# More idle memsets on GpSimd, and another spread of the edge batches over the mixer's turns

## The chip, the cores and the metric

The kernel runs on one core of a Trainium2 chip. A core has five engines that work side by side and meet at semaphores: PE (TensorE: matmuls, with weight loads listed as PEld), DVE (VectorE), ACT (ScalarE), POOL (GpSimd) and SP (SyncE, which here only issues DMAs). 16 DMA engines move data. The metric is the time of one execution in microseconds; lower is better.

## The reference, cut to what matters

Two layers over a graph of 6250 nodes with 256 features and 100,000 edges. Each layer adds to `x` a graph part, which sums rows over the edges, and a dense part, which needs no edges, and then a feed-forward part.

```python
xn = _layernorm(x)
# layer 0, graph part: a weighted sum of the source rows of each node's edges
msgs = edge_vals[:, None] * xn[edge_src]
agg = segment_sum(msgs, edge_dst, num_segments=6250)
# layer 0, dense part ("mixer"): DEPTH = 4 times
x = x + _linear_attn(_layernorm(x), ...)
x = x + (gelu(_layernorm(x) @ W1[i] + b1[i]) @ W2[i] + b2[i])
# then a mixture of 8 experts; layer 1, graph part: softmax over each node's edges
v = leaky_relu(a1[row] + a2[col])
att = exp(v - m[row]) / s[row]
out = segment_sum(att[:, None] * h[col], row)
```

What the change touches is how the edge sums are fed and when they are taken. It changes none of the values.

## The kernel before, in words

The edges are sorted twice into buckets of 128 nodes, by destination (`sorted_dst`, for layer 0) and by source (`sorted_src`, for layer 1). A sort ends in a spread: 784 indirect DMAs on POOL, each of which writes 128 edge records to their places (lines 248 and following; `pool_spread_first`, `pool_spread_second`). The sorted edges are then read back, 128 at a time, by 880 indirect DMAs that gather the 128 source rows of 1 KB (`pool_gather`, L305). Eight gathers are a batch; there are NB = 110 batches. A batch is scaled by its edge weights on ACT (`act_scale`, L334, 8 instructions), matched with a one-hot matrix that DVE makes, and summed by 16 matmuls on PE (`pe_sum`, L345) in four units; DVE adds the sums up (L326).

The gathered rows lie in a ring of GR = 5 buffers: batch n may be gathered only when batch n - 5 has been summed.

After every four indirect DMAs, of every kind, POOL makes a pause: PAUSES memsets of a small tile, each waiting for the one before it.

```python
def pool_pause(self, pool):
    for _ in range(PAUSES):
        if self.pauses:
            pool.wait_ge(self.idled, self.pauses)
        self.nc.gpsimd.memset(self.idle[:, :], 0.0).then_inc(self.idled, 1)
```

The dense part of layer 0 runs in turns. `mixer_rows` makes four passes over 25 chunks of 250 nodes; a turn is one chunk, and passes 1 to 3 have a turn 25 more, which only attends. In passes 1 to 3 a turn holds the feed-forward of its chunk and the attention projections of the chunk before; in pass 4 the latter are missing. Each engine works through its instructions in the order in which they are written. Which batches PE sums in which turn is a fixed table, `works`: entry i of pass p lists them. ACT scales the batches of turn i + 1 already in turn i: the first after the gelu of the second of four quarters (`curve(p, m, 1)`), further ones after the third. The wait for the landing of the gathers (`act.wait_ge(self.landed[...])`) therefore stands in the middle of ACT's turn, ahead of the gelus that PE's down projection (`lower_part`, L1235) needs.

POOL's order is fixed too: the rest of the first spread (752 of the 784), then `pool_prepare` (the sorted records are loaded, the indices cast), then the 110 gathers, with pieces of the second spread between them. `share_of` says after which batch how many DMAs of the second spread stand. What is left of it follows beside the two next stages, `message` (80) and `experts` (the rest). The stage after those, which is called forward here, sums layer 1's messages: POOL gathers 110 batches again (L2048), from a ring of five buffers, with a pause after every four, and 100 of the steps stand in a loop over the 25 chunks, four to a chunk.

Of the kernel before, what the change touches and what calls it, by code (L numbers as in the profile page):

```python
# [21 lines left out]
NCH = N // CW  # L22
# [141 lines left out]
NB = 110  # L164
# [1 line left out]
ST = 2 * NPR  # L166
SLOTS = ST * P
FOUR = 4
PAUSES = 4
FAR = 64  # L170
ROWS2 = FAR + HB
MIDDLE = 56320
# [5 lines left out]
class Edges:  # L178
# [94 lines left out]
# [5 lines that stand above are left out]
            self.pauses += 1  # L278
# [1703 lines left out]
GR = 5  # L1982
# [1623 lines left out]
def network(nc, a, out_d, parts=None):  # L3606

    parts = parts or {}

    def dram(name, shape):  # L3610
        return parts.get(name) or nc.dram_tensor(name, shape, F32).ap()
    fm = [P, 2, N]
    c_d = {n: a[f"c_{n}"] for n in ("mean", "ident", "identb", "iota", "upper", "blocks1", "blocks2", "tri", "pick", "before")}
    xn_rows = dram("xn_rows", [N, D])
    orders = [[dram(f"sorted_{n}", [SLOTS, 3]), nc.dram_tensor(f"bucket_{n}", [NPR], I32).ap()] for n in ("dst", "src")]
    mix_rows, qT = dram("mix_rows", [N, D]), dram("qT0", fm)
    norm_d, u = dram("degree_norm", [NODES]), dram("u", fm)
    mixer, factors = nc.alloc_sbuf_tensor("mixer", [P, 2, D], F32), nc.alloc_sbuf_tensor("factors", [P, 4], F32)
    keep, sums, scratch = ExitStack(), ExitStack(), ExitStack()
    edges = Edges(nc, scratch, keep, sums, orders[0:2], xn_rows)  # L3620
    open_stage(nc, "open", a["x"], xn_rows, (a["dst"], a["src"]), a["edge_weight"], orders, edges, c_d)

    in_message = 80
    first, turns = NCH + 1 + 18, 3 * (NCH + 1) + NCH
    even = [(i + 1) * NB // (turns - first) - i * NB // (turns - first) for i in range(turns - first)]
    share = [0] * first + even + [0]
    plan = [list(range(e - k, e)) for e, k in zip(itertools.accumulate(share), share)]
    works = [None] + [plan[p * (NCH + 1):(p + 1) * (NCH + 1) + 1] + [[]] for p in range(4)]  # L3630
    share_of = {n: 2 * FOUR for n in range(GR - 1, NB - GR, 5)}
    until = dict(zip(sorted(share_of), itertools.accumulate(share_of[n] for n in sorted(share_of))))
    start = max(until.values())
    with nc.Block() as block:
        span = Span(nc, "mixer", block)

        @block.gpsimd
        def _(pool):
            edges.pool_spread_first(pool, EARLY_SPREAD, ET)
            edges.pool_prepare(pool)  # L3640
            for n in range(NB):
                edges.pool_gather(pool, n)
                if n in share_of:
                    edges.pool_spread_second(pool, until[n] - share_of[n], until[n])

        def of(name):
            return a[f"L0_mix_{name}"][0]
        attend_rows(nc, "attend0", span, edges, [[]] * (NCH + 1), xn_rows, qT, mixer, c_d, of("ln1_g"), of("ln1_b"), of("Wq"), of("Wk"), of("Wv"), of("Wo"), of("bo"))
        mixer_rows(nc, "mixer0", span, edges, works, xn_rows, mix_rows, qT, mixer, c_d, a)
    scratch.close()  # L3650
    g = {n: a[f"L0_gnn_{n}"] for n in ("eps_weight", "w1", "w2", "gamma1", "beta1", "gamma_h", "beta_h")}
    x2_rows, xn1_rows, h_rows, scores = dram("x2_rows", [N, D]), dram("xn1_rows", [N, D]), dram("h_rows", [N, D + 2]), dram("scores", [2, N])
    f = {n: a[f"L0_ffn_{n}"] for n in ("router_w", "w1", "b1", "w2", "b2")}
    with Phase(nc, "ahead") as ph:
        ahead = Ahead(ph, a["x"], xn_rows, mix_rows, c_d, f["router_w"], f["w1"], f["w2"], f["b1"], f["b2"])
        message_layer(nc, "message0", ahead, edges, xn_rows, u, norm_d, factors, c_d, g["eps_weight"], g["w1"], g["w2"],
                      g["gamma1"], g["beta1"], g["gamma_h"], g["beta_h"], (start, start + in_message))
        experts_project(nc, "experts", ahead, u, factors, x2_rows, xn1_rows, h_rows, f["w1"], f["w2"],
                        a["L1_gnn_W_layer"], a["L1_gnn_b_layer"], a["L1_gnn_w_a"], a["L1_gnn_b_a"], scores, edges, start + in_message)

    m = {n[7:]: v for n, v in a.items() if n.startswith("L1_mix_")}
    qT1, mix1_rows = dram("qT1", [32, 1, N]), dram("mix1_rows", [N, D])
    held, later = ExitStack(), ExitStack()
    ms = Messages(nc, held, later, edges, h_rows)
    with nc.Block() as block:
        span = Span(nc, "second", block)

        @block.gpsimd
        def _(pool):
            ms.pool_prepare(pool)  # L3670
            for n in range(NB):
                ms.pool_gather(pool, n)

        ready = ForwardAhead(nc, later, m["ln2_g"], m["ln2_b"], m["W1"], m["b1"], m["W2"], m["b2"])
        attend_low(nc, "attend1", span, ms, scores, ready, xn1_rows, qT1, mixer, c_d, m["ln1_g"], m["ln1_b"], m["Wx"], m["bx"], m["Wq"], m["Wk"], m["Wv"],
                   m["Wo"], m["bo"])
        forward_messages(nc, "forward1", span, ms, ready, 1, 32, xn1_rows, qT1, mixer, mix1_rows, c_d)
    later.close()


    m = {n[7:]: v for n, v in a.items() if n.startswith("L1_ffn_")}
    close_tokens(nc, "close", ms, out_d, mix1_rows, x2_rows, c_d, m["wr"], m["br"], m["w1"], m["b1"], m["w2"], m["b2"])
    held.close()
    sums.close()
    keep.close()
# [80 lines left out]
```

## Time and profile before

| | |
|---|---|
| median of 3 runs | 6012.79 us (6006.1 to 6022.9) |
| the profiled execution | 6012.79 us, its span 6011.0 us |
| PE / DVE / ACT / POOL busy | 88% / 56% / 49% / 65% of the span |
| mean granted TensorE clock | 0.945 |
| stages (us from the span's start) | mixer passes 1 to 4: 444 to 3131; message: 3141 to 3261; experts: to 4132; attention and forward of layer 1: to about 5580; close: to the end |

Busy time is the time in which an engine executes; issuing, waiting and branching are not in it. POOL's indirect DMAs count as busy while POOL builds them. Between two of them stand about 0.3 us in which POOL waits for nothing that the trace shows ("issue"), so a POOL that never rests shows about 79% busy, as 118 of 150 us.

### The profile page before, as it was taken

Reading aid. Unit: us, or ns where it says so; the run is one execution under the profiler, and the core shown is the slowest. Engines: PE = TensorE matmul, PEld = TensorE weight load, DVE = VectorE, ACT = ScalarE, POOL = GpSimd, SP = SyncE. Lnnn points to the kernel's source line nnn. Section 1 sums busy time; section 2 is a strip of 40 time slices with the busy share of each in tenths; the row PEclk is TensorE's granted clock in tenths of the full one; section 3 lists DMA queues with packets and bytes.
Section 4 is the critical chain, followed back from the end, with each engine's and each line's share of the span. In section 5 each row is a group of like instructions: output and inputs, shape, how many; then the busy total and the mean of one; then the engine's idle time right before and its main releaser. Section 6 shows DMA issues by size and latency. Waiting matters only on the chain. (4 is left out here: it accounts for less than half of the span.)

```text
span 6011.0 us, 89987 instructions
## 1 busy us (share of the span) xinstructions
PE 5262.5 (88%) x25856; PEld 4437.4 (74%) x25856; DVE 3352.9 (56%) x8788; ACT 2917.8 (49%) x7114; POOL 3925.8 (65%) x6674
## 2 busy tenths in 40 slices
PE   5579998999989999889967999996777778777899
PEld 2468887888878888777756888884456666666688
DVE  8667775445545555333325555554667777776541
ACT  6345554556555555454534333332445555555444
POOL 1677777776766766777747777774347777777000
PEclk8799999999999999999988999997789999998899
DMA  2322112113333333333455122213223333336301
GB/s 68 91 77 52 46 50 59 48 50 108 117 94 98 105 102 99 106 105 102 101 67 156 48 58 57 55 47 98 70 70 104 103 103 106 104 103 96 92 28 35
DMA packets 378209, 493.21 MB, mean 82 GB/s; under 512 B 97664, under 2 KB 315640, under 8 KB 375288
## 3 DMA queue, kind: packets, MB, share of 16 engines
q0 software_dynamic: 135008, 236.92, 16.8%
q1 hardware_dynamic: 242712, 250.54, 14.2%
q8 instruction: 213, 3.49, 0.2%
q14 instruction: 276, 2.26, 0.1%
HBM read 385.16 MB, written 102.04 MB: 81 GB/s over the span
## 5 line engine op out<-in xcount | busy, mean ns | idle before, releaser
L305 POOL DMA_INDIRECT edges_g<-xn_rows,edges_idx x880 | 867.9, 986 | 378.3 <-issue 232.4
L2048 POOL DMA_INDIRECT messages_g<-h_rows,edges_record x880 | 840.3, 955 | 397.2 <-issue 231.3
L248 POOL DMA_INDIRECT sorted_dst<-edges_record,edges_place x784 | 801.6, 1022 | 362.1 <-issue 216.2
L248 POOL DMA_INDIRECT sorted_src<-edges_record,edges_place x784 | 772.8, 986 | 297.5 <-issue 214.9
L1235 PE MATMUL mixer_y_ps<-mixer_w,mixer_g 128*125 128x256 f32 x3200 | 747.0, 387 | 40.5 <-ACT mixer_g L1381 40.1
L1224 PE MATMUL mixer_f_ps<-mixer_f_out,mixer_w 128*128 128x250 f32 x3200 | 750.5, 378 | 4.8 <-issue 3.6
L277 POOL MEMSET edges_idle<- 128x96 f32 x3328 | 618.0, 186 | 143.5
L1235 PEld LDWEIGHTS mixer_y_ps<-mixer_w,mixer_g 128*125 128x125 f32 x3200 | 605.5, 192 | 135.0 <-ACT mixer_g L1381 46.2
L1224 PEld LDWEIGHTS mixer_f_ps<-mixer_f_out,mixer_w 128*128 128x128 f32 x3200 | 602.9, 192 | 72.1 <-issue 5.9
L2220 PE MATMUL messages_s_ps<-messages_g,messages_one 128*128 128x257 f32 x1760 | 460.6, 407 | 98.0 <-DVE messages_one L2131 91.8
L326 DVE TENSOR_TENSOR edges_acc<-edges_acc,mixer_s_ps 128x257 f32 x440 | 186.3, 423 | 502.7 <-PE mixer_s_ps L345 432.9
L2220 PEld LDWEIGHTS messages_s_ps<-messages_g,messages_one 128*128 128x128 f32 x1760 | 335.4, 200 | 170.3 <-DVE messages_one L2131 119.7
L1381 ACT ACTIVATE mixer_g<-mixer_f_ps,mixer_b 128x250 f32<-128x250 f32 x800 | 329.1, 463 | 251.0 <-PE mixer_f_ps L1224 248.9
L345 PE MATMUL mixer_s_ps<-edges_g,edges_one 128*128 128x257 f32 x1760 | 427.0, 382 | 0.7 <-DVE edges_acc L326 0.2
L334 ACT ACTIVATE edges_g<-edges_g,edges_rec 128x256 f32<-128x256 f32 x880 | 361.9, 500 | 68.6 <-DMA edges_g<-xn_rows,edges_idx 68.6
L345 PEld LDWEIGHTS mixer_s_ps<-edges_g,edges_one 128*128 128x128 f32 x1760 | 333.7, 191 | 52.6 <-DVE edges_acc L326 6.4
L2166 ACT ACTIVATE messages_heldT<-messages_hT_ps 128x512 bf16<-128x512 f32 x220 | 130.0, 591 | 418.1 <-PE messages_hT_ps L2198 417.8
L3093 DVE SCALAR_TENSOR_TENSOR experts_acc<-experts_y_ps,experts_comb,experts_acc 125x256 f32<-125x256 f32 x400 | 174.9, 479 | 264.3 <-PE experts_y_ps L2870 262.6
L2143 DVE SCALAR_TENSOR_TENSOR edges_acc<-edges_acc,messages_fade,messages_s_ps 128x257 f32 x440 | 211.1, 480 | 156.1 <-issue 77.9
L2870 PE MATMUL experts_y_ps<-experts_w,experts_g 128*125 128x256 f32 x1200 | 283.6, 380 | 0.0
L2861 PE MATMUL experts_f_ps<-experts_tT,experts_w 128*128 128x250 f32 x1200 | 282.6, 378 | 0.0
L2157 ACT ACTIVATE messages_held<-messages_one,messages_a2s 128x128 f32<-128x128 f32 x880 | 268.9, 389 | 0.4 <-DVE messages_a2s L2068 0.4
(543 smaller groups left out, 10461.0 us busy)
## 6 DMA issues: line engine op xcount, KB each, us to landing
mixer_q<-qT SPq DMA_DIRECT2D x100, 250.0 KB
mix_rows<-mixer_rows SPq DMA_DIRECT2D x100, 250.0 KB
qT<-mixer_qT SPq DMA_DIRECT2D x75, 250.0 KB, 3.0
mixer_rows<-mix_rows SPq DMA_DIRECT2D x75, 250.0 KB
edges_g<-xn_rows,edges_idx POOLq DMA_INDIRECT x880, 3.1
messages_g<-h_rows,edges_record POOLq DMA_INDIRECT x880
sorted_dst<-edges_record,edges_place POOLq DMA_INDIRECT x784
sorted_src<-edges_record,edges_place POOLq DMA_INDIRECT x784
```

Source lines behind the costliest of these rows:

```text
L248: self.nc.gpsimd.indirect_dma_start(self.orders[s][0], bass.IndirectOffsetOnAxis(self.place[s][:, j:j + 1], 0), self.record[s][:, j, :], N ...
L277: self.nc.gpsimd.memset(self.idle[:, :], 0.0).then_inc(self.idled, 1)
L305: self.nc.gpsimd.indirect_dma_start(self.g[n % GR][:, j, 0:D], None, self.table_d, bass.IndirectOffsetOnAxis(self.idx[:, t:t + 1], 0)).the ...
L334: ins = self.nc.scalar.activation(self.g[n % GR][:, j, 0:D], self.g[n % GR][:, j, 0:D], ACT.Copy, scale=self.rec[:, t:t + 1, 2])
L345: mm = self.nc.tensor.matmul(s_ps[u % 2][:, 0:D + 1], self.one[n % 2][:, 2 * k + t, :], self.g[n % GR][:, 2 * k + t, :], start=(t == 0), s ...
L1224: mm = nc.tensor.matmul(f_ps[j % 2][:, h * CW:(h + 1) * CW], w1[:, k, g0:g0 + P], ln2.out[m % 2][:, k, :], start=(k == 0), stop=(k == 1))
L1235: mm = nc.tensor.matmul(yps[:, t, :], g[:, j, t * TT:(t + 1) * TT], w2[:, j, :], start=(j == 0), stop=(j == FG - 1))
L1381: last = nc.scalar.activation(g[:, 2 * j + h, :], f_ps[j % 2][:, h * CW:(h + 1) * CW], ACT.Gelu, bias=b1[p - 1][:, 2 * j + h:2 * j + h + 1])
L2048: self.nc.gpsimd.indirect_dma_start(self.g[n % GR][:, j, :], None, self.table_d, bass.IndirectOffsetOnAxis(self.idx[:, t:t + 1], 0)).then_inc(
L2220: mm = self.nc.tensor.matmul(self.s_ps[u % 2][:, 0:D + 1], self.one[n % ONES][:, 2 * k + t, :], self.g[n % GR][:, 2 * k + t, 0:D + 1], sta ...
L2861: mm = nc.tensor.matmul(f_ps[n % 3][:, h * CW:(h + 1) * CW], w1(e)[:, k, h * P:(h + 1) * P], tT[c % 2][:, k, :], start=(k == 0), stop=(k = ...
L2870: mm = nc.tensor.matmul(yps[m % 2][:, j, :], g[n % 4][:, k, j * TT:(j + 1) * TT], w2(e)[:, k, :], start=(k == 0), stop=(k == 1))
```

## The change

The pause grows from four memsets to five, everywhere. The table of batches to turns is written out: pass 2 sums one batch in each of turns 12 to 25 (before: the first in turn 18), pass 3 one and two by turns for twelve turns and then two, pass 4 two in each turn. In sums: 14, 46 and 50 batches in passes 2, 3 and 4, before 14, 49 and 47. The second spread's pieces move forward: 64 DMAs after batch 4, then 8 after every third batch from 9 to 42, in all 160. Before it was 8 after every fifth batch from 4 to 104, in all 168. So eight DMAs more are left to the experts stage.

```diff
-PAUSES = 4
+PAUSES = 5
...
-    first, turns = NCH + 1 + 18, 3 * (NCH + 1) + NCH
-    even = [(i + 1) * NB // (turns - first) - i * NB // (turns - first) for i in range(turns - first)]
-    share = [0] * first + even + [0]
-    plan = [list(range(e - k, e)) for e, k in zip(itertools.accumulate(share), share)]
+    share = [[0] * (NCH + 1), [0] * 12 + [1] * 14, [1, 2] * 6 + [2] * 14, [2] * NCH + [0]]
+    ends = list(itertools.accumulate(itertools.chain(*share)))
+    plan = [list(range(e - k, e)) for e, k in zip(ends, itertools.chain(*share))]
     works = [None] + [plan[p * (NCH + 1):(p + 1) * (NCH + 1) + 1] + [[]] for p in range(4)]
-    share_of = {n: 2 * FOUR for n in range(GR - 1, NB - GR, 5)}
+    share_of = {n: 2 * FOUR for n in range(9, 45, 3)}
+    share_of[GR - 1] = 16 * FOUR
```

ACT's order in turn 11 of pass 2, before (`edges_g0` to `edges_g4` are the ring's buffers, `mixer0_g` the gelu's output, L772 and L769 the layer norm's root):

```order
L1381 ACTIVATE mixer0_g<-mixer0_f_ps1,mixer0_b11 128x250 x2
L1404 ACTIVATE mixer0_qT0<-mixer0_u_ps 128x500
L1381 ACTIVATE mixer0_g<-mixer0_f_ps0,mixer0_b11 128x250 x2
L1381 ACTIVATE mixer0_g<-mixer0_f_ps1,mixer0_b11 128x250 x2
L1442 ACT_TABLE_LOAD
```

The same place on ACT after the change:

```order
L1381 ACTIVATE mixer0_g<-mixer0_f_ps1,mixer0_b11 128x250 x2
L1404 ACTIVATE mixer0_qT0<-mixer0_u_ps 128x500
L334 ACTIVATE edges_g0<-edges_g0,edges_rec 128x256 x8
L1381 ACTIVATE mixer0_g<-mixer0_f_ps0,mixer0_b11 128x250 x2
L1381 ACTIVATE mixer0_g<-mixer0_f_ps1,mixer0_b11 128x250 x2
L1442 ACT_TABLE_LOAD
```

The scaling of batch 0, with its wait for the gathers, now stands in turn 11; before it stood six turns later, in turn 17, at the same place of the turn.

POOL's order behind batch 4 before (`g4` is batch 4, the next `g0` is batch 5, `g1` batch 6):

```order
L305 DMA edges_g4<-xn_rows,edges_idx 128x256 x4
L277 MEMSET edges_idle 128x96 x4
L248 DMA sorted_src<-edges_record1,edges_place1 112640x3 x4
L277 MEMSET edges_idle 128x96 x4
L248 DMA sorted_src<-edges_record1,edges_place1 112640x3 x4
L277 MEMSET edges_idle 128x96 x4
L305 DMA edges_g0<-xn_rows,edges_idx 128x256 x4
L277 MEMSET edges_idle 128x96 x4
```

And after; the pair of spread and pause stands there 16 times before the `g0` of batch 5 comes:

```order
L305 DMA edges_g4<-xn_rows,edges_idx 128x256 x4
L277 MEMSET edges_idle 128x96 x5
L248 DMA sorted_src<-edges_record1,edges_place1 112640x3 x4
L277 MEMSET edges_idle 128x96 x5
L248 DMA sorted_src<-edges_record1,edges_place1 112640x3 x4
L277 MEMSET edges_idle 128x96 x5
```

So batch 5 is gathered behind sixteen groups of four spread DMAs where two stood, and every group carries five memsets.

## Rows read from the trace of the kernel before

**Rows 1.** Timeline of POOL (start us, us, what, idle before it): a spread group.

```profile
1343.11 0.96 POOL L248 DMA_INDIRECT sorted_dst<-edges_record,edges_place  x1 [0.16 <-issue]
...
1347.86 0.91 POOL L277 MEMSET edges_idle<- 128x96 f32 x4
1348.93 0.96 POOL L248 DMA_INDIRECT sorted_dst<-edges_record,edges_place  x1 [0.16 <-issue]
```

**Rows 2.** Page, part 5: the memsets (xcount | busy, mean ns | idle before).

```profile
L277 POOL MEMSET edges_idle<- 128x96 f32 x3328 | 618.0, 186 | 143.5
```

**Rows 3.** Timeline of POOL: batch 0's first and last gather.

```profile
1363.64 1.12 POOL L305 DMA_INDIRECT edges_g<-xn_rows,edges_idx  x1 [0.28 <-POOL edges_idx L297]
...
1373.34 0.95 POOL L305 DMA_INDIRECT edges_g<-xn_rows,edges_idx  x1 [0.30 <-issue]
```

**Rows 4.** Timeline of POOL: the spread piece after batch 4.

```profile
1423.67 1.86 POOL L248 DMA_INDIRECT sorted_src<-edges_record,edges_place  x1 [0.17 <-issue]
```

**Rows 5.** Tile edges_g: its DMAs from issue to landing, over the whole run.

```profile
DMA to landing us min/median/max: 2.7/3.1/12.3
```

**Rows 6.** Stretches (us, busy and count of PE, PEld, DVE, ACT, POOL; PEclk, DMA share, GB/s).

```profile
202.00:1355.00 1153.00, 1081.91 (x5376) 943.76 (x5377) 731.04 (x1694) 573.91 (x1400) 910.23 (x1504) 0.97 0.21 56
450.00:1005.00 555.00, 551.04 (x2765) 487.19 (x2763) 403.65 (x814) 287.00 (x667) 441.36 (x694) 1.00 0.20 53
2474.00:3068.00 594.00, 537.29 (x2392) 455.68 (x2391) 201.72 (x412) 295.39 (x649) 468.75 (x800) 0.94 0.44 101
4462.00:5495.00 1033.00, 823.08 (x4465) 665.97 (x4463) 743.55 (x1985) 573.42 (x1521) 811.21 (x1426) 0.96 0.39 104
```

**Rows 7.** Timeline of ACT in pass 2: the scale's place in turns 11 and 17.

```profile
1278.60 0.59 ACT L1404 ACTIVATE mixer_qT<-mixer_u_ps 128x500 f32<-128x500 f32 x1
...
1412.75 3.29 ACT L334 ACTIVATE edges_g<-edges_g,edges_rec 128x256 f32<-128x256 f32 x8
```

**Rows 8.** Timeline of PE: L1235 in turn 11; starts of turns 12, 18, 19, 20.

```profile
1284.92 3.62 PE L1235 MATMUL mixer_y_ps<-mixer_w,mixer_g 128*125 128x256 f32 x16
1294.42 1.86 PE L1224 MATMUL mixer_f_ps<-mixer_f_out,mixer_w 128*128 128x250 f32 x8
1428.10 1.86 PE L1224 MATMUL mixer_f_ps<-mixer_f_out,mixer_w 128*128 128x250 f32 x8
1453.85 1.43 PE L1224 MATMUL mixer_f_ps<-mixer_f_out,mixer_w 128*128 128x250 f32 x6
1484.21 1.86 PE L1224 MATMUL mixer_f_ps<-mixer_f_out,mixer_w 128*128 128x250 f32 x8
```

**Rows 9.** Timeline of PE: pass 4's first matmul and its last sum.

```profile
2460.08 3.26 PE L1224 MATMUL mixer_f_ps<-mixer_f_out,mixer_w 128*128 128x250 f32 x7 [1.21 <-issue]
3128.11 1.90 PE L345 MATMUL mixer_s_ps<-edges_g,edges_one 128*128 128x257 f32 x8
```

**Rows 10.** Timeline of PE late in pass 4: one form warm, then after an idle stretch.

```profile
3044.53 1.89 PE L1213 MATMUL mixer_a_ps<-mixer,mixer_q 128*125 128x256 f32 x8
3085.70 3.78 PE L1213 MATMUL mixer_a_ps<-mixer,mixer_q 128*125 128x256 f32 x8 [16.49 <-DMA mixer_q<-qT]
```

**Rows 11.** Waits in 2460:3070 (us in total, times, longest).

```profile
ACT edges_g L334 <- DMA edges_g<-xn_rows,edges_idx: 68.6, 14, 14.1
```

**Rows 12.** Timeline of POOL: pass 4's first gather, and forward's first without rest.

```profile
2474.13 0.95 POOL L305 DMA_INDIRECT edges_g<-xn_rows,edges_idx  x1 [13.94 <-PE mixer_s_ps L345]
4462.47 0.95 POOL L2048 DMA_INDIRECT messages_g<-h_rows,edges_record  x1 [30.50 <-PE messages_s_ps L2220]
```

**Rows 13.** POOL's own waits over the whole run.

```profile
POOL sorted_src L248 <- POOLq L81: 82.1, 2, 73.5
POOL messages_bucket L2041 <- POOLq L88: 56.1, 1, 56.1
```

**Rows 14.** Waits in 4600:5400.

```profile
DVE messages_a2s L2068 <- DMA messages_g<-h_rows,edges_record: 85.5, 64, 2.9
POOL messages_g L2048 <- PE messages_s_ps L2220: 1.9, 12, 0.2
```

## The prediction

> **What bounds the kernel now.** I read the stretches of the whole run first. They show no single bound. Through passes 1 to 3 of the mixer PE never rests: a turn without edge sums takes (1428.10 - 1294.42) / 6 = 22.28 us, one with one batch 25.75, one with two 30.36 [rows 8]. In pass 4 and in the forward stage it is POOL that never rests: 468.75 of 594 us and 811.21 of 1033 us [rows 6], the 79% of an engine that only issues indirect DMAs. So I read POOL next. The timeline gives its group of four DMAs and a pause: 5.82 us from start to start, of which the four memsets span 0.91 [rows 1]. A memset takes 0.186 us [rows 2], so the step between two is (0.91 - 0.186) / 3 = 0.24. **A fifth memset costs POOL 0.24 us in every group.** Last come the waits, which tell where POOL's pace reaches another engine: in pass 4 ACT waits 68.6 us for gathers to land [rows 11]; in forward DVE waits for them in 64 of some 69 batches, while POOL waits 1.9 us in all [rows 14]. Beside message and experts POOL is done early: it waits 82.1 us at the barriers of these two stages, of which 82.1 - 73.5 = 8.6 is experts', and 56.1 us at experts' end [rows 13].
>
> **The first edge batch.** From 202 to 1355 us POOL issues 1504 / 2 / 4 = 188 groups of the first spread [rows 6], without a wait for another engine. Five memsets make that 188 x 0.24 = 45 us longer, so the first gather moves from 1363.6 to about 1408.6 [rows 3]. Batch 0's last gather starts 9.7 us later (+0.24), and a gather lands 3.1 us after its issue, in the median [rows 5]: batch 0 is there at 1408.6 + 9.9 + 3.1 = 1421.6.
>
> The new table has ACT scale it in turn 11. ACT comes to that place 0.5 us behind the qT copy, at 1279.1 [rows 7]. It waits there until 1421.6, or 142.5 us, and everything behind it waits too: the gelus of the third and fourth quarter, then PE's down projection, then all. PE has some cover: L1235 starts at 1284.92 [rows 8] and does the first half of its 16 matmuls (1.8 us) from gelus that are done, until 1286.7. Without the wait ACT would be through its scaling (3.29) and the next gelus (0.8) at 1283.2. So 3.5 us of the wait are hidden, and **PE stands still for 139 us**. Before, this wait cost nothing: the place was turn 17, at 1412.75, 36 us after the landing at 1376.4. Note that even with four memsets the batch would come 1376.4 - 1279.1 = 97 us too late for turn 11.
>
> **The sixth batch.** Batch 5 is gathered behind five batches and 16 spread groups. Five batches took 1423.67 - 1363.64 = 60.0 us [rows 3, 4]; ten pauses add 2.4, so the piece begins at 1408.6 + 62.4 = 1471.0. 16 groups of 5.82 + 0.24 = 6.06 are 97.0, which gives 1568.0, and batch 5 has landed 13.0 us later, at 1581. PE's turn 12 starts at 1294.4 + 139 + 2.5 = 1435.9; the 2.5 is the clock: the first matmuls after a long rest run at half speed, as 3.78 us for what takes 1.89 [rows 10], and about 0.6 more. Four turns of 25.75 later turn 16 starts at 1538.9, and ACT is at its place 6.9 us into it (1412.75 - (1428.10 - 22.28)). It waits until 1581, or 35 us; 3.5 + 1.7 (two of the four side sums of 0.87) is cover: 30 us, and 2.5 for the clock. Together the two rests cost 139 + 30 + 5 = 174 us.
>
> **Passes 2 and 3 otherwise.** The first batch in a turn costs PE 25.75 - 22.28 = 3.47 us, the second 4.61. Before, pass 2 had 14 batches in 8 turns, seen in six of them as 11 batches; now one each. Over turns 12 to 23: before 6 x 22.28 + 177.9 = 311.6, after 12 x 25.75 = 309.0; in the last two turns one batch fewer, 4.6. That gives 7 us back. Pass 3 sums three batches fewer, 14 us. POOL does not bind here: at 30.36 us a turn it needs 2 x 2 x 6.1 = 24.4, and 3 batches with one spread piece are 8 groups, 49 us in two turns of 56.1. Pass 4 starts 174 - 21 = 153 us late, at 2613.
>
> **Pass 4.** It goes by POOL. Before: from 2474.1 to 3068 it issued 800 / 8 = 100 groups (84 of gathers, 16 of spread), 5.94 us each [rows 6, 12]. The last sum ended 3130.0, 62 us later, and the pass took 669.9 [rows 9]. After: no spread is left in it, POOL is again five batches ahead at its start (65 of 110), and 45 batches are 90 groups of 5.94 + 0.24 = 6.18, 556 us. With the same 14 us at the head and the same 62 at the end the pass takes 632. That is 38 us less, although it sums three batches more. PE, at 537 us busy in 594, has room for them (10 us). The mixer ends 153 - 38 = **115 us later**.
>
> **Message and experts.** 20 pauses in message are 4.8 us against a slack of 8.6. Experts gets 134 + 2 groups: 136 x 0.24 + 2 x 5.82 = 44 us against 56.1. Both are hidden, at nothing; if the cover were gone on both, it would be 49. I take 0.
>
> **Forward.** From 4462.5 to 5495 POOL made 1426 / 16 = 89 batches without rest [rows 6, 12, 14], 11.6 us each. Each gets two more memsets: 89 x 0.48 = **43 us**. The cover, DVE's 1.2 us wait per batch, lies on the other side: POOL leads, so a slower POOL is only waited for longer. Bounds: 0, if something else closes the loop, and 86, if the ring's way round (a sum frees the buffer of the gather five batches on) takes the pause in twice. The five or six batches after 5495 wait for slow landings anyway and get nothing.
>
> At the bounds of the pause itself: the trace has no fifth memset. The nearest rows say 0.24; below that it is nothing where POOL stands in a wait.
>
> **Sum.** 174 - 21 - 38 + 43 = 158 us on the span of 6011.0, with 1.8 around it: 6171 us. The profiled execution is the median run itself (6012.8), so no scaling.
>
> **Skill.** In 450:1005 a group takes 555 / (694 / 8) = 6.40 us instead of 5.82 [rows 6], while DVE does 404 us of work. The Trainium skill (SBUF — State Buffer, "SBUF: two separate sides") says that DVE and GpSimd share a port pair that one of them holds for a whole instruction, and that descriptors for GpSimd's DMAs are not written in that time. By that rule those 0.58 us are lock time, and a longer pause may fall into it and cost nothing there; no row before the change shows it, and it is the third rival below.
>
> **Rivals.** (a) *The relief without the stall*: the edge rows are there when turn 11 wants them. Then 21 + 38 come back against 43: 6011 - 16 + 2 = 5997, faster by 0.27%, and 5954 if forward pays nothing. It would decide if batch 0 landed by 1282.6, 94 us earlier than even before, or 188 groups at (1153 - 94) / 188 = 5.63 us with all pauses; no group of that stage is below 5.8 [rows 1]. I see next to nothing for it. (b) *Forward is not paced by POOL*: DVE and PE close a loop of their own near 11.6 us, and its 43 us go: 6128. For it: POOL did wait 12 times, 0.2 us at most. Against it: DVE waits for landings in nearly every batch [rows 14]. (c) *The pause hides in DVE's work in pass 1*: 87 of the 188 groups take no longer, 21 us of the first stall, and as much of the sixth batch's arrival shifts along with PE, so it counts once: 6150. (d) *Worse*: PE rests in short stretches in pass 4 and forward and falls to its lower clock of 1.2 GHz more often, or the cover in experts goes; each rest with 2.5 us, for a dozen turns, plus 12 to 49: 6200 to 6225. (e) *No change in the end*: the stall is worked off because POOL gathers ahead in it. The ring holds five batches, 5 x 3.47 = 17 us of PE work, and 158 would be needed.
>
> **How the numbers follow.** My forecast has 0.60, (b) 0.09, (c) 0.14, (d) 0.12, (a) 0.03, (e) 0.02. Of the forecast's own spread most is the stall (139 by rows, give or take 8) and forward (38 to 48): 6155 to 6187. The range takes in (b) and the near part of (d): 6128 to 6205. A measurement tells 0.3%, 18 us, from no change: faster 0.03, same 0.03, slower 0.94.
>
> **What would show it.** In the profile after: one rest of PE of some 139 us at 1286 us, ended by ACT's gelu, with ACT waiting for the landing of `edges_g`; a second of about 30 us near 1551; a POOL group of 6.06 us; pass 4 in about 632 us without the 10 us waits; POOL's wait at experts' end down to about 12 us; 12.05 us a batch in forward. The prediction is wrong if PE does not rest at turn 11, if the mixer's end is not 105 to 125 us later, or if forward's batches stay at 11.6.

## The result: 2.7% slower, and the profile after

The changed kernel takes 6172.6 us (median of 4 runs, 6167.8 to 6177.4) against 6010.0 before: ratio 1.0267, interval 1.0249 to 1.0285. The forecast was 6171. The profiled execution of the changed kernel is a long one, with a span of 6201.4 us, 30 more than those four. Where it stands against the forecast stage by stage is told below; as no profile of the four shorter ones was kept, how the 30 us are shared among the stages is not shown.

PE's timeline in the changed kernel shows both rests that were forecast (start us, us, what; in brackets the idle time before it and what ended it):

```profile
1297.17 1.89 PE L1235 MATMUL mixer_y_ps<-mixer_w,mixer_g 128*125 128x256 f32 x8
1425.94 3.78 PE L1235 MATMUL mixer_y_ps<-mixer_w,mixer_g 128*125 128x256 f32 x8 [126.88 <-ACT mixer_g L1381]
...
1586.05 3.78 PE L1235 MATMUL mixer_y_ps<-mixer_w,mixer_g 128*125 128x256 f32 x8 [28.93 <-ACT mixer_g L1381]
```

The first eight matmuls of L1235 run from gelus that are done, then PE stands still in the middle of the down projection. The eight after each rest take 3.78 us instead of 1.89, at half clock: the granted clock of 1426:1430 is 0.50, that of 1500:1550 is 1.00. ACT's timeline names the cause:

```profile
1421.88 3.30 ACT L334 ACTIVATE edges_g<-edges_g,edges_rec 128x256 f32<-128x256 f32 x8 [130.03 <-DMA edges_g<-xn_rows,edges_idx]
...
1581.99 3.30 ACT L334 ACTIVATE edges_g<-edges_g,edges_rec 128x256 f32<-128x256 f32 x8 [34.51 <-DMA edges_g<-xn_rows,edges_idx]
```

The scaling of batch 0 waits for its landing until 1421.9 (forecast 1421.6), that of batch 5 until 1582.0 (forecast 1581). PE is out of the first rest at 1425.9, which is 1286.7 + 139 of the forecast. The rest is 12 us shorter than forecast because in this execution PE came 12 us late to it. It is 11 us late already at the mixer's start: some 9 us gather in many small waits in the attention stage ahead of the mixer, and the wait for the first load of q is 12.7 us where the kernel before has 10.2. A late PE waits less for the same arrival, so these 12 us are not in the sum.

POOL's timeline has the longer pause, and the piece of spread behind batch 4:

```profile
1409.13 1.05 POOL L305 DMA_INDIRECT edges_g<-xn_rows,edges_idx  x1 [0.28 <-POOL edges_idx L297]
...
1413.96 1.14 POOL L277 MEMSET edges_idle<- 128x96 f32 x5
1415.25 0.95 POOL L305 DMA_INDIRECT edges_g<-xn_rows,edges_idx  x1 [0.16 <-issue]
...
1471.51 1.01 POOL L248 DMA_INDIRECT sorted_src<-edges_record,edges_place  x1 [0.17 <-issue]
...
1520.48 0.97 POOL L248 DMA_INDIRECT sorted_src<-edges_record,edges_place  x1 [0.16 <-issue]
...
1526.54 0.97 POOL L248 DMA_INDIRECT sorted_src<-edges_record,edges_place  x1 [0.16 <-issue]
```

Five memsets span 1.14 us against 0.91 [rows 1], and a group takes 1526.54 - 1520.48 = 6.06 us. The first gather is 45.5 us later than in [rows 3].

The stretches of the changed kernel (busy and count of PE, PEld, DVE, ACT, POOL; clock, DMA share, GB/s) answer [rows 6]:

```profile
450.00:1005.00 555.00, 550.05 (x2745) 485.57 (x2745) 398.99 (x807) 287.56 (x661) 440.31 (x751) 0.99 0.20 53
2637.00:3192.00 555.00, 525.39 (x2432) 447.26 (x2431) 208.86 (x425) 304.67 (x672) 437.80 (x808) 0.99 0.48 114
4608.00:5660.00 1052.00, 829.93 (x4357) 670.19 (x4356) 730.79 (x1943) 560.89 (x1482) 822.62 (x1568) 0.94 0.38 99
```

A group counts nine instructions now. In pass 4 POOL makes 808 / 9 = 90 groups in 555 us, 6.17 each, and PE's clock is 0.99 where it was 0.94. In forward it makes 1568 / 18 = 87 batches in 1052 us, 12.08 each, where it was 11.6.

Two waits of POOL itself in the changed kernel, against [rows 12] and [rows 13]:

```profile
POOL sorted_src L248 <- POOLq L81: 84.3, 2, 71.1
POOL messages_bucket L2041 <- POOLq L88: 13.2, 1, 13.2
```

POOL's wait at experts' end has shrunk from 56.1 to 13.2 us, so POOL itself is not late. But the forecast "at nothing" is wrong all the same. Behind its last spread group POOL clears an accumulator in one long memset (L283), and that memset has moved to the very end of experts. Timelines of POOL, DVE and PE in the changed kernel:

```profile
4244.03 10.62 POOL L283 MEMSET edges_acc<- 128x12593 f32 x1
4244.71 9.97 DVE L3124 COPY experts_scores<-experts_row 125x4 f32<-125x4 f32 x1
4256.21 1.09 PE L2827 MATMUL experts_turn_ps<-ahead_ident,experts_n 125*128 125x125 f32 x4 [12.01 <-DVE experts_n L3113]
```

And the same places of the last chunk in the kernel before, where the memset ran from 4062.7 to 4073.3:

```profile
4117.02 0.17 DVE L3124 COPY experts_scores<-experts_row 125x4 f32<-125x4 f32 x1
4117.93 1.09 PE L2827 MATMUL experts_turn_ps<-ahead_ident,experts_n 125*128 125x125 f32 x4 [1.40 <-DVE experts_n L3113]
```

A copy that takes DVE 0.17 us takes 9.97 beside the memset and ends when the memset ends, and PE waits 12.0 us for DVE instead of 1.4. In the kernel before the memset held DVE too (the copy took 8.15 us at 4067.8), but in the middle of experts, where PE then waited 5.0 us. From its first matmul of L2870 to its last matmul of all, experts takes 825.9 us before and 834.3 after; with the tables alone, where no copy falls beside the memset, 818.5. So POOL costs time here without being late itself, and how much depends on where its memset comes to lie.

Where the two profiled executions stand at each stage's end, by first and last instructions (us):

| | before | after | later by | forecast |
|---|---|---|---|---|
| mixer pass 1 starts | 444.4 | 455.7 | 11 | 0 |
| pass 3 starts | 1674.5 | 1844.3 | 170 | 167 |
| pass 4 starts | 2460.1 | 2622.5 | 162 | 153 |
| mixer's last sum | 3130.0 | 3252.3 | 122 | 115 |
| experts end | 4125.8 | 4264.1 | 138 | 115 |
| forward's first gather without rest | 4462.5 | 4608.1 | 146 | 115 |
| forward's last gather | 5566.2 | 5756.8 | 191 | 158 |

The excess of about 32 us over the forecast comes in pieces: 9 in passes 2 and 3, where four turns with one batch take 27.2 us instead of 25.8, less 2 in pass 4, 8 in message, 8 in experts by the memset above, 7 in the attention of layer 1, 2 in forward. The slow turns show neither in the kernel with the tables alone nor in the one with a short first spread (below), both of which have the same table of batches, so I put them down to this execution. The 8 in experts have a cause that comes with the change. Message, from the mixer's last sum to the first L2870, takes 177.5 us here and 171 to 174 in the three other profiles with five memsets there, against 168 to 170 in the four with four and 164 to 167 in the four with fewer. So some 3 us of its 8 seem to come with the fifth memset; POOL still waits 13.2 us for the others at the stage's end, and by which way it slows them is not shown. The other executions of the changed kernel are 30 us shorter; which pieces they lack is not shown.

### The profile page after: what moved, and what is told of

The parts are those of the page before. It is cut to its first block and busy times, and to the rows that moved or that the text cites. A ratio compares the mean times of both kernels' runs of the same rounds, so it can differ in the third digit from the quotient of the medians.

```text
span 6201.4 us, 90819 instructions
## 1 busy us (share of the span) xinstructions
PE 5288.0 (85%) x25856; PEld 4441.4 (72%) x25856; DVE 3351.8 (54%) x8788; ACT 2926.2 (47%) x7114; POOL 4066.0 (66%) x7506
## 5 line engine op out<-in xcount | busy, mean ns | idle before, releaser
L277 POOL MEMSET edges_idle<- 128x96 f32 x4160 | 769.6, 185 | 192.4
L1235 PE MATMUL mixer_y_ps<-mixer_w,mixer_g 128*125 128x256 f32 x3200 | 730.8, 381 | 161.8 <-ACT mixer_g L1381 161.8
L1235 PEld LDWEIGHTS mixer_y_ps<-mixer_w,mixer_g 128*125 128x125 f32 x3200 | 594.5, 189 | 251.2 <-ACT mixer_g L1381 164.2
L2220 PE MATMUL messages_s_ps<-messages_g,messages_one 128*128 128x257 f32 x1760 | 484.1, 422 | 133.3 <-DVE messages_one L2131 71.7
L2220 PEld LDWEIGHTS messages_s_ps<-messages_g,messages_one 128*128 128x128 f32 x1760 | 349.4, 208 | 214.7 <-DVE messages_one L2131 89.0
L3093 DVE SCALAR_TENSOR_TENSOR experts_acc<-experts_y_ps,experts_comb,experts_acc 125x256 f32<-125x256 f32 x400 | 174.9, 479 | 264.2 <-PE experts_y_ps L2870 192.4
L2870 PE MATMUL experts_y_ps<-experts_w,experts_g 128*125 128x256 f32 x1200 | 283.5, 379 | 4.2 <-ACT experts_g L2927 3.8
```

What stands on the lines that cost most here:

```text
L1235: mm = nc.tensor.matmul(yps[:, t, :], g[:, j, t * TT:(t + 1) * TT], w2[:, j, :], start=(j == 0), stop=(j == FG - 1))
L2220: mm = self.nc.tensor.matmul(self.s_ps[u % 2][:, 0:D + 1], self.one[n % ONES][:, 2 * k + t, :], self.g[n % GR][:, 2 * k + t, 0:D + 1], sta ...
L2870: mm = nc.tensor.matmul(yps[m % 2][:, j, :], g[n % 4][:, k, j * TT:(j + 1) * TT], w2(e)[:, k, :], start=(k == 0), stop=(k == 1))
```

## The experiments

Each kernel was timed beside the kernel before on the same chip, which gave 6018 to 6021 us there; differences are taken against that.

**The tables alone.**

```diff
-PAUSES = 5
+PAUSES = 4
```

> The changed kernel with four memsets in a pause again; both tables stay changed. Theory (POOL's pace meets the table of turns): batch 0 lands at 1376, turn 11 wants it at 1279, so PE still rests about 94 us, and again about 24 at turn 16; 21 come back in passes 2 and 3 and about 50 in pass 4. The mixer ends 48 us late, forward is as before: 6057 us. Rival (the fifth memset makes the stall): without it there is none, the tables only give, and the time is 5940 to 5990. Rival (the two parts add up): 6172 minus what the pause alone costs.

6060.7 against 6018.0: +43, ratio 1.0061 (1.0040 to 1.0082). PE's rests there:

```profile
PE mixer_y_ps L1235 <- ACT mixer_g L1381: 116.7, 2, 94.2
```

94.2 us of rest at turn 11 as worked out, 22.6 at turn 16 (the line gives both together, and the longest). The stall is not made by the fifth memset: the table asks for batch 0 before POOL can have it, with four memsets too. The table gives much back: from pass 2's start to pass 4's, this profile loses 102 us, of which the rests and their half clock are 122, so 20 come back (forecast 21); pass 4 takes 617.6 us against 669.9, 52 back. Forward takes as long as before (1104 us from its first gather without rest to its last).

**The fifth memset alone.**

```diff
-PAUSES = 4
+PAUSES = 5
```

> The kernel before with five memsets in a pause; tables as before. Theory: batch 0 lands at 1421.6, turn 17 wants it at 1412.75, so a rest of only 5 to 9 us; pass 4 is paced by POOL with 100 groups, so 100 x 0.24 = 24 us; forward 43 us. Together 67 to 80 us: 6082 (6077 to 6091). Rival (forward is not paced by POOL): 6040. With tables_only at +48 this would give +120 by addition, 40 less than the +161 measured: the rest is that 45 us of delay cost 45 us of stall only under the new table, where no cover is left.

6090.1 against 6018.0: +72, ratio 1.0115 (1.0098 to 1.0132).

```profile
PE mixer_y_ps L1235 <- ACT mixer_g L1381: 7.2, 1, 7.2
```

The first gather comes at 1409.2 here too, 45.6 us late, and PE rests 7.2 us for it. So the parts do not add up: 43 + 72 = 115, together 163. Most of the missing 48 is one delay that is paid only under the new table. There the fifth memset makes the two rests longer by 52 us (from 116.7 to 140.2 + 28.9, taking the first rest from the next experiment, where PE was not late against the gather); under the old table, which has 36 us of cover, it costs 7.2 and 2.5 for the clock. That is 43 of the 48; the other 5 are not placed. Mixer and forward are later by 30 and 38.

**The pieces where they were, the rest as changed.**

```diff
-    share_of = {n: 2 * FOUR for n in range(9, 45, 3)}
-    share_of[GR - 1] = 16 * FOUR
+    share_of = {n: 2 * FOUR for n in range(GR - 1, NB - GR, 5)}
```

> The changed kernel with the second spread's pieces as before (8 after every fifth batch from 4 to 104); five memsets and the new table of batches stay. Theory: the rest at turn 11 stays at 139 us, the one at turn 16 (30 us, from the 16 groups behind batch 4) goes; but pass 4 again has 16 groups of spread and now 50 batches, all paced by POOL at 6.18 us: 106 groups or so, 655 us and the ends, so it is longer than before by 30 to 40. 6172 - 30 + 70 to 100: 6230 (6210 to 6245). Rival (the pieces' place matters only through the second rest): 6140.

6234.4, ratio 1.0349 (1.0332 to 1.0366): +216 against the kernel before on its chip, where the changed kernel has +163, so 54 us more. PE rests once in passes 1 to 3, 140.2 us against the 139 of the forecast; PE and the first gather both come 6 to 7 us late here, so the rest is not shortened. The second rest is gone.

```profile
1433.02 1.22 PE L1235 MATMUL mixer_y_ps<-mixer_w,mixer_g 128*125 128x256 f32 x2 [140.16 <-ACT mixer_g L1381]
```

Pass 4 takes 724 us instead of 630, and ACT waits 110.9 us for gathers in it, 21 times:

```profile
ACT edges_g L334 <- DMA edges_g<-xn_rows,edges_idx: 110.9, 21, 13.9
```

Moving the pieces out of pass 4 is the best part of the change: for 30 us of rest in pass 2 it saves 94 in pass 4, and 54 in the end.

**Five memsets in forward only.** `pool_pause` takes the number as an argument here, with PAUSES as its default.

```diff
-                self.edges.pool_pause(pool)
+                self.edges.pool_pause(pool, 5)
```

> The kernel before; only the pauses behind layer 1's gathers (L2051) have five memsets. Theory: forward's 89 batches after its first are paced by POOL, 0.48 us each: +43 us, 6053 (6050 to 6057), nothing ahead of forward changed. Rival (DVE's and PE's own loop sets forward's pace): +0 to +15. Rival (the ring takes the pause in twice): +86.

6062.4 against 6018.0: +44, ratio 1.0070 (1.0053 to 1.0087). In the profile, which is 42 us longer than that of the kernel before, 37 lie between the first gather without rest and the last; the other 4 were there before it. A batch takes 11.99 us instead of 11.58. Forward is paced by POOL, and the ring does not double the pause.

**One memset in the pauses of the first spread, five in all others.**

```diff
-                self.pool_pause(pool)
+                self.pool_pause(pool, 1)
```

> The changed kernel, but the pauses of the first spread alone have one memset; all later ones keep five. Theory (the stall is a late arrival under a table without cover): 188 groups x 4 x 0.24 = 179 us earlier, batch 0 lands at about 1243, ahead of turn 11's 1279; both rests go, the tables' relief of 21 + 38 us stays and so does forward's +43: 6010 - 59 + 43 = 5994 (5980 to 6010), 175 us under the changed kernel. Rival (the stall comes from the load on PE or ACT in turns 11 to 25, not from the arrival): still 6120 or more.

6018.1 against 6021.1: -3 where I had -16, ratio 0.9995 (0.9986 to 1.0005). That is no change from before and outside the range given. Against the changed kernel's +163 it is 166 us less, where I had 175. The rest at turn 11 is gone. I had overlooked that the one at turn 16 is not: the 16 groups behind batch 4 still keep batch 5 until 15 us after its time.

```profile
1416.75 1.89 PE L1235 MATMUL mixer_y_ps<-mixer_w,mixer_g 128*125 128x256 f32 x8
1428.11 2.50 PE L1235 MATMUL mixer_y_ps<-mixer_w,mixer_g 128*125 128x256 f32 x5 [9.47 <-ACT mixer_g L1381]
```

That turn takes 37.6 us instead of 25.8. The memset at experts' end costs again:

```profile
4073.88 12.71 DVE L3124 COPY experts_scores<-experts_row 125x4 f32<-125x4 f32 x1
4086.64 0.61 PE L2916 MATMUL experts_turn_ps<-ahead_ident,experts_scores 125*50 125x125 f32 x2 [13.26 <-DVE experts_scores L3124]
```

From experts' first matmul to layer 1's first gather it takes 840 us here, 842 in the changed kernel, 833 in the kernel before and 826 with the tables alone. The first gather came at 1248.9, 160 us earlier than with five memsets, not 179. What the tables gain is then about what the fifth memset costs in the later stages, 41 us of it in forward. The rival (the stall comes from load in those turns) is out.

**One memset everywhere, with the old and with the new tables; and two with the new.** The edit is the one number, `PAUSES = 1` or `2`.

> The kernel before with one memset in a pause. Theory: nothing waits for the first spread, so its 135 us give nothing; pass 4 is paced by POOL until PE's 23 us a turn take over: -60 us; forward 89 batches x 3 x 0.48 = 127 us, as long as POOL leads (PE is busy 9.2 us of a batch, POOL would need 10.2): 5823 (5810 to 5860). Rival (the pause spares another engine or the DMA queue, so fewer memsets make each group longer): less than half of that, 5920 or more. Rival (forward's loop of DVE and PE takes over at once): 5950.

> The changed kernel with one memset in a pause. Theory: batch 0 lands at 1243 and turn 11 finds it there; the mixer ends 88 us earlier than in the kernel before, 28 earlier than in old_one; forward as in old_one: 5795 (5780 to 5835). Rival (the new tables cost by themselves): not faster than old_one.

> The changed kernel with two memsets in a pause. Theory: batch 0 lands at 1421.6 - 135 = 1287 against 1279, so turn 11 rests about 5 us and turn 16 about 12; mixer -64 us against the kernel before; forward -85: 5861 (5845 to 5890). Rival (the pause's cost is not linear): off this line between new_one and the changed kernel by over 30 us.

5861.0, 5840.1 and 5878.7 against 6021.1: -160, -181 and -142; ratios 0.9736 (0.9720 to 0.9752), 0.9701 (0.9685 to 0.9717), 0.9766 (0.9750 to 0.9782). The order is as expected, and the new table is the faster one once its batch is there (21 us). But less is saved than I gave, by 27, 34 and 7 us, and the first two lie outside the ranges given. There are three reasons. First, forward: with the new tables and one memset it takes 1008 us from its first gather without rest to its last, 95 less than before, where I had 127; with the old tables it saves 99.

```profile
POOL messages_g L2048 <- PE messages_s_ps L2220: 35.5, 53, 2.1
DVE messages_a2s L2068 <- DMA messages_g<-h_rows,edges_record: 13.3, 19, 1.1
```

These waits of 4500:5300 are the reverse of [rows 14]: POOL now waits for sums 53 times and DVE seldom for a landing. The stretch gives 10.5 us a batch, where POOL alone would take 2 x 5.07 (the group's rows stand at the end of this document):

```profile
4381.00:5330.00 949.00, 811.99 (x4505) 665.25 (x4503) 748.00 (x2006) 576.24 (x1536) 720.75 (x903) 0.97 0.44 114
```

903 instructions at ten a batch are 90 batches. So the rival I gave a tenth, a loop of DVE and PE, is real, but at 10.5 us and not at 11.6. Second, the end of pass 4, with the new tables and one memset:

```profile
2986.82 3.77 PE L1213 MATMUL mixer_a_ps<-mixer,mixer_q 128*125 128x256 f32 x8 [28.84 <-DMA mixer_q<-qT]
```

PE rests 28.8 us for a load of q where it was 16.5 before [rows 10]; with the old tables it is 16.7. That led to the last pair. Third, with two memsets the first gather comes at 1295.1 and not at 1274, so PE rests more than the 5 and 12 us expected:

```profile
PE mixer_y_ps L1235 <- ACT mixer_g L1381: 32.7, 2, 19.1
```

That the time of this one fell into its range all the same is in part luck: the mixer gained 40 us where I had 64, and message and experts gained 13 where I had nothing.

**Empty slots that name different rows.** The sorted lists have 880 tiles of 128 slots for 784 tiles of edges; empty slots are prefilled with row 0, weight 0 and lane -1. The last tiles hold nothing else, so all 128 lanes of a gather read one row. This edit gives each lane another row (48 times its number); what the slots add stays zero.

```diff
...
+            sp.dma_start(lane[:, :], c_d["iota"][0:1, :].rearrange("o p -> p o")).then_inc(lane_in, 16)
...
-            sp.wait_ge(blanked, 2)
+            sp.wait_ge(blanked, 3)
...
+                if v == 4:
+                    dve.wait_ge(lane_in, 16)
+                    dve.wait_ge(blanked, 2)
+                    nc.vector.tensor_scalar(blank[:, :, 1], blank[:, :, 2], lane[:, 0:1], 48.0, ALU.add, ALU.mult).then_inc(blanked, 1)
```

> The kernel before, but the empty slots of the sorted lists, whose gathers all read row 0, name 128 different rows (48 times the partition). Seen in all traces: the last 6 to 8 batches of both gather runs have DMA packets of 0.8 us instead of 0.23, and pass 4 ends with a rest of 16.5 us for a load of q queued behind them. Theory (many lanes that read one row are slow): the packets stay at 0.23 us, the q rest of 16.5 us and its 2.5 us of half clock go, forward's last six batches take 70 instead of 79 us: -28 us, about 5990 (5980 to 6000). Rival (the end is slow for another cause, such as the pace of the queue): no change.

5979.9 against 6020.6: -41 us, ratio 0.9933 (0.9919 to 0.9946), where I had -28. That is just outside the range given. The DMA share at the end of forward's gathers, in the kernel before and then in this one (last two columns: share of the 16 engines, GB/s):

```profile
5510.00:5570.00 60.00, 46.35 (x239) 38.00 (x238) 38.03 (x104) 29.70 (x81) 40.65 (x72) 0.86 0.98 84
```

```profile
5480.00:5540.00 60.00, 50.87 (x266) 41.01 (x265) 44.66 (x126) 31.14 (x87) 47.27 (x82) 0.91 0.34 97
```

In these 60 us 36 gathers are issued in the kernel before and 42 in this one; they fill the engines to 0.98 with one row and to 0.34 with 128 rows. The rest for q is gone: the mixer ends 17 us earlier although it began 5 later, and forward is 14 us shorter from its first gather without rest to its last sum.

> new_one (the changed tables, one memset in a pause) with the same spreading of the empty slots' rows. new_one rests 28.8 us for the load of q and its half clock. Theory: that rest goes, and forward's end is shorter by 10 to 20: 5840 - 31 - 15 = 5794 (5780 to 5810), the fastest so far. Rival as in pads_before: 5840.

5786.5 against 6020.6, ratio 0.9612 (0.9597 to 0.9627): the fastest version, 3.9% under the kernel before and 6.4% under the changed one, each taken against the kernel before on its chip.

## Why the prediction was right, and where its terms were off

- **A fifth memset costs 0.24 us a group**: 6.06 us a group, +45.5 us on 188. Right.
- **First rest, 139 us**: 140.2 with the old pieces; 126.9 in the profiled execution, which came 12 late; 94.2 with four memsets (given as "97 us too late", less the cover of 3.5). Right, and the cover as well.
- **Second rest, 30 us**: 28.9. Right. Removing the pieces removed it.
- **Passes 2 and 3 give back 21**: 20 in the run with the tables alone. Right.
- **Pass 4 takes 632 us**: 629.8. The reasoning (90 groups of POOL at 6.18) was right as well; they took 6.17, and most turns 25 us. With four memsets it is 617.6, with most turns at 23.1 us, so pass 4 is near the point where PE's 23 us a turn take over, which the prediction only touched.
- **Message and experts hidden, at nothing**: wrong. POOL's wait at the end went from 56.1 to 13.2, forecast 12, as worked out. But the sum looked only at whether POOL comes in time, and not at what its last work does to DVE: the 10.6 us memset moved to experts' last chunk, and experts takes 8 us longer than before; message takes some 3 us longer wherever it has five memsets. The term is nearer 10 us than 0 in this profile. Rival (d) had a loss in experts, but by POOL's own lateness.
- **Forward +43**: +44 in the run with five memsets there alone, with an interval of 32 to 52. In the five profiles with five memsets the stretch is 45, 41, 38, 38 and 37 us longer, so 43 is rather high, but of the right kind; the bounds of 0 and 86 were both away.
- **The sum, 158**: 162.6 by the medians. The difference is within what the chips' medians vary by (the kernel before gave 6010, 6018 and 6021). That it is so small is in part luck: experts and message were put at nothing and are not, and the profiled execution is 32 us over the forecast. What in the four shorter executions made up for it, no profile shows.
- **The rival from the skill.** The Trainium skill (SBUF — State Buffer, "SBUF: two separate sides") gave a case in which the pause hides in pass 1. A group in 450:1005 took 6.40 us before and takes 555 / (751 / 9) = 6.65 after: +0.25, nothing is hidden. That section of the Trainium skill ties the stopped descriptors to DVE instructions in a two-port mode. The 0.6 us over the plain group are still there, and most of them lie in the DMAs themselves (376.94 us for 348 of them in that stretch before, 1.08 each, where [rows 1] has 0.96). That fits, but no run here shows that they are lock time. The Trainium skill says in the same section that whoever starts first, DVE in such a mode or GpSimd, holds the pair for its whole instruction and the other fully blocks. The trace agrees with that at experts' end, with POOL as the holder: 9.97 us for a copy of 0.17.

What I did not have is the size of things beyond four memsets downward: forward's own loop at 10.5 us, the rest at turn 16 that stays when only the first spread gets short, the saving of 160 instead of 179 us there, and the tail that reads one row. The forecast had the tail's 62 us as a constant, which held since neither part of the change touches it. Why the first spread saved 19 us less than counted, its profile shows: POOL comes earlier to a barrier at which all engines meet and waits 33.6 us there instead of 24.4, and 12 times it waits for the landing of its own spread DMAs, 14.8 us in all, which it never did with five memsets:

```profile
POOL sorted_dst L248 <- POOLq L88: 33.6, 1, 33.6
POOL sorted_dst L248 <- DMA sorted_dst<-edges_record,edges_place: 14.8, 12, 2.5
```

## What to carry to other kernels

A table that says in which turn a producer's work is consumed has to be checked against the producer's arrival, not against the consumer's load: a wait in the middle of an in-order engine stops everything behind it, and from the point where the cover ends each microsecond of delay costs one. Two edits that share such a cover must be priced together; here they cost 43 and 72 us apart and 163 together. And where a table is blamed, look at the pace of the producer first: with one memset in the pause the kernel with the same tables is 3% faster than before, of which the pace alone gives 160 us and the tables 21. Last, an engine that is in time can still hold up another: ask also where its long instructions come to lie when it is slowed.

## What the runs showed of the hardware that was not expected

- Gathers whose 128 lanes all read one row of 1 KB in HBM keep the DMA engines busy about three times as long as gathers of different rows: a share of 0.98 against 0.34, at 84 and 97 GB/s. Plain loads issued by another engine are late beside them: PE rests for a load of q at pass 4's end in every profile with one row, 14.1 us in the changed kernel, 16.5 in the kernel before and 28.8 with the new tables and one memset. With the rows spread that wait is gone in both kernels.
- A long memset on POOL holds a copy on DVE until it ends: 9.97 us instead of 0.17 in the changed kernel. With a short first spread the copy is held through the memset and the two shorter POOL instructions behind it, 12.71 us. Not every DVE instruction is held: with the tables alone a pair of DVE's SCALAR_TENSOR_TENSOR (L3093) takes 0.88 us beside the memset, as it does elsewhere.
- The pauses behind POOL's DMAs bought no time that these runs show. With one memset a group still goes at its own pace in forward, 4802.20 - 4797.13 = 5.07 us, and with either table each kernel with fewer memsets was the faster one:

```profile
4797.13 0.95 POOL L2048 DMA_INDIRECT messages_g<-h_rows,edges_record  x1 [0.17 <-issue]
...
4801.84 0.20 POOL L277 MEMSET edges_idle<- 128x96 f32 x1
4802.20 0.96 POOL L2048 DMA_INDIRECT messages_g<-h_rows,edges_record  x1 [0.16 <-issue]
```
